# Moving a head-choosing gate into the end of the cross attention ahead of it

**Trace summary.** How to read it: one execution, slowest core, us unless ns; L and a number is a source line. 1 busy time by engine, 2 the same in 40 slices (tenths; PEclk the granted TensorE clock), 3 DMA queues, 4 the chain that set the end, 5 groups by cost and what they waited for, 6 DMA issues and landing times. The chain is left out here.

```text
span 738.7 us, 12022 instructions
## 1 busy us (share of the span) xinstructions
PE 586.2 (79%) x3622; PEld 507.3 (69%) x3623; DVE 497.5 (67%) x960; ACT 292.3 (40%) x536; POOL 312.2 (42%) x261
## 2 busy tenths in 40 slices
PE   4578999964397999999999986777006989989985
PEld 4468888953275898888888874457004878867874
DVE  5598888857406889898889857574702566566562
ACT  2144445412035787787878830223100121111120
POOL 4335344427012443343444312045470295699144
PEclk9699999995599999999999998865556999999998
DMA  6112111100342313222131002833425034044000
GB/s 212 29 34 53 30 28 29 29 1 7 87 116 49 81 43 76 55 63 67 43 87 44 1 1 82 295 104 150 163 101 180 16 147 180 7 161 157 29 14 4
DMA packets 28727, 56.47 MB, mean 76 GB/s; under 512 B 4410, under 2 KB 15675, under 8 KB 26634
## 3 DMA queue, kind: packets, MB, share of 16 engines
q1 hardware_dynamic: 24810, 49.64, 22.4%
q0 software_dynamic: 1776, 4.23, 1.6%
q10 hardware_dynamic: 2096, 2.05, 0.9%
HBM read 31.58 MB, written 8.21 MB: 54 GB/s over the span
## 5 line engine op out<-in xcount | busy, mean ns | idle before, releaser
L880 POOL TENSOR_SCALAR h_p<-h_p,h_rs 128x1024 f32<-128x1024 f32 x64 | 72.1, 1126 | 131.9 <-DVE h_rs L972 131.8
L979 DVE TENSOR_REDUCE h_nmx<-h_psS 128x1 f32<-128x1024 f32 x64 | 78.1, 1221 | 22.3 <-PE h_psS L1070 21.0
L959 DVE TENSOR_TENSOR h_pTl<-h_psT,h_pTh 128x512 fp32r<-128x512 f32 x128 | 81.5, 678 | 4.4 <-ACT h_pTh L907 4.4
L907 ACT CAST h_pTh<-h_psT 128x512 fp32r<-128x512 f32 x128 | 69.3, 590 | 29.6 <-PE h_psT L1030 29.4
L929 ACT ACTIVATE h_p<-h_psS,h_nmx 128x1024 f32<-128x1024 f32 x64 | 72.2, 1128 | 17.7 <-DVE h_nmx L979 17.7
L1041 PE MATMUL h_psO<-h_pTh,h_vs 128*128 128x256 f32 x256 | 70.0, 307 | 3.1 <-DVE h_oT L967 2.3
L308 POOL TENSOR_TENSOR a_p<-a_p,a_rs 128x616 f32<-128x616 f32 x32 | 39.0, 1219 | 74.7 <-DVE a_rs L355 74.7
L1030 PE MATMUL h_psT<-ident,h_p 128*128 128x128 f32 x512 | 67.4, 273 | 1.3 <-DVE h_pTl L959 1.2
L1030 PEld LDWEIGHTS h_psT<-ident,h_p 128*128 128x128 f32 x512 | 59.2, 140 | 11.2 <-issue 3.3
L1041 PE MATMUL h_psO<-h_pTl,h_vs 128*128 128x256 f32 x256 | 63.7, 282 | 0.0
L1500 POOL TENSOR_TENSOR wl<-wst,wh 128x1024 fp32r<-128x1024 f32 (+1 forms) x18 | 56.0, 3110 | 2.7
(11 more groups left out here) (262 smaller groups left out, 1475.0 us busy)
## 6 DMA issues: line engine op xcount, KB each, us to landing
wst<-in_m_w SPq DMA_DIRECT2D x16, 1024.0 KB, 6.0
bias<-in_m_b SPq DMA_DIRECT2D x8, 640.0 KB, 8.8
h_kh<-h_hi SPq DMA_DIRECT2D x32, 128.0 KB, 2.4
h_kl<-h_lo SPq DMA_DIRECT2D x32, 128.0 KB, 2.4
rows<-c_blank SPq DMA_DIRECT2D x1, 3250.0 KB, 18.7
xg<-rows SPq DMA_DIRECT2D x1, 2990.0 KB, 11.1
a_qs<-a_qhi SPq DMA_DIRECT2D x16, 128.0 KB, 2.3
a_qs<-a_qlo SPq DMA_DIRECT2D x16, 128.0 KB, 2.3
```

The source lines that it names most:

```text
L880: pool.tensor_scalar(pr[:, u % 4], pr[:, u % 4], rs[:, u:u + 1], 0.0, ALU.mult, ALU.add).then_inc(pn_ready, 1)
L907: act.copy(pTh[u // QP % 2][:, hf * HK:(hf + 1) * HK, u % QP * P:(u % QP + 1) * P], psT[hf][:]).then_inc(pT_hi, 1)
L959: vec.tensor_tensor(pTl[u // QP % 2][part], psT[hf][:], pTh[u // QP % 2][part], ALU.subtract).then_inc(pT_lo, 1)
L979: vec.tensor_reduce(nmx[:, u:u + 1], psS[u % 2][:], AX.X, ALU.max, negate=True).then_inc(max_ready, 1)
```

**Old kernel.**

- median of three runs: 739.4 us
- the profiled execution: 740.46 us, span 738.7 us
- TensorE matmul busy: 586.2 us (79%)
- VectorE / ScalarE / GpSimd busy: 497.5 / 292.3 / 312.2 us (67 / 40 / 42%)
- mean granted TensorE clock: 0.896

**Task.**

```python
x = x + xattn(layernorm(x), ctx, ctx, mask)        # 16 heads of 16, 77 context rows
# gated self attention: 16 heads of 64, of which 4 are active in each sequence
x_ = layernorm(x)
dist = softmax(mean(x_ @ Wr + br, axis=1))          # [2, 16]
idx = sort(top_k(dist, 4))
Q, K, V = (take heads idx of (x_ @ W + bias) for W in (Wq, Wk, Wv))
x = x + softmax(Q K^T / 8) V @ Wo + bo
x = x + mlp_context(layernorm(x))
x = x + top1_moe(layernorm(x))                      # 8 experts
```

**Patch.** The statistics of a finished tile are taken inside the cross attention's loop, two steps behind. Four tile pairs are normalised after the loop, three more between its last outputs, and the last pair behind the last output; TensorE's transposes of them stand between its last steps, and ScalarE copies them out and sums them. The weights of all 16 heads are loaded into SBUF during the loop, and GpSimd scales the queries' weights and builds constants there. The choice runs with 32 partitions (one per sequence and head) instead of on one, with small matmuls for sums over partitions; chosen heads are copied within SBUF by VectorE and ScalarE, at a register's offset. In the gated attention the first head's projections come first, then batch 0's values; the third projection and batch 1's values follow between the first three softmax steps. The output bias is added to x by GpSimd within the softmax steps, one tile at every fourth.

```diff
...
+                if 1 <= n <= 4:
+                    for k in range(KD):
+                        heads = slice((n - 1) * NA, n * NA)
+                        sp.dma_start(fw[:, k, heads], io["f_w"][:, k, heads]).then_inc(fw_in, 16)
...
             copy_p(end, -2)
+
+            def token_tiles(b, first, last, ps, piece):
+                for k in range(KD):
+                    act.activation(xnT2[:, k, b * S + first * P:b * S + last * P], ps(k), ACT.Identity,
+                                   accum_out=part[:, k, b, piece:piece + 1]).then_inc(gx_sb, 1)
+
+            act.wait_ge(gx_ps, 1)
+            token_tiles(0, 0, CH, lambda k: psS[0][:, k], 0)
             copy_p(end, -1)
+            act.wait_ge(gx_ps, 2)
+            token_tiles(1, 0, CH, lambda k: psS[1][:, k], 0)
             copy_h(end, -1)
+            act.wait_ge(gx_ps, 3)
+            for b in range(B):
+                token_tiles(b, CH, NT - 1, lambda k: psS[k][:, b, 0:(NT - 1 - CH) * P], 1)
+            act.wait_ge(gx_ps, 4)
+            token_tiles(0, NT - 1, NT, lambda k: psT[:, 0, k * P:(k + 1) * P], 2)
...
+                    if isinstance(i, int) and n == NT - 2:
+                        (scale_queries, heads_constants, slot_constants, column_constants)[u]()
+                    if isinstance(i, int) and n == NT - 1 and u == 1:
+                        gate_power(0, 0, CH)
+
+            def gate_power(at, first, last):
+                pool.wait_ge(g_var, at + 1)
+                r = grstd[:, :, first:last]
+                pool.tensor_tensor(r, r, mhalf[:].unsqueeze(2).to_broadcast([P, B, last - first]),
+                                   ALU.pow).then_inc(g_rstd, 1)
...
+                    if u == 3 and n >= 2:
+                        output_stats(i, c - 2)
+                    if u == 3 and isinstance(i, int) and n == NT - 2:
+                        gate_variance(0, CH, CH)
                 return link.n - start
+
+            def output_stats(i, n):
+                at = i * 2 + n
+                vec.wait_ge(x_read, reads(i * 2 + n + 2) + 1)
+                for b in range(B):
+                    vec.bn_stats(final[:, at + b * NF, :], x_all[:, at + b * NT, 0:D])
+
+            def gate_variance(first, seen, last):
+                for b in range(B):
+                    for n in range(first, seen):
+                        ins = vec.bn_aggr(t["mv"][:, b * NT + n, :], final[:, b * NF + n, :])
+                link(ins)
+                vec.tensor_scalar(grstd[:, :, first:last], gmv[:, :, first:last, 1], EPS, None,
+                                  ALU.add).then_inc(g_var, 1)
...
+            def gate_normalise(tiles, first):
                 for j, tile in enumerate(tiles):
...
+                    ins = vec.tensor_scalar(gxn[:, first + j], x_all[:, tile, 0:D], t["mv"][:, tile, 0:1],
+                                            t["rstd"][:, tile:tile + 1], ALU.subtract, ALU.mult)
+                ins.then_inc(gx_ready, 1)
...
+            vec.wait_ge(g_rstd, 1)
+            gate_normalise(range(0, CH), 0)
+            gate_normalise(range(NT, NT + CH), CH)
             add_output(end, -2)
             vec.wait_ge(x_read, reads(NT) + 1)
...
+            gate_variance(CH, NT - 2, NT - 1)
+            vec.wait_ge(g_rstd, 2)
+            vec.wait_ge(gx_ps, 2)
+            gate_normalise([b * NT + n for b in range(B) for n in range(CH, NT - 1)], 0)
             add_output(end, -1)
             vec.wait_ge(x_read, reads(NT) + 2)
...
+            vec.wait_ge(g_rstd, 3)
+            gate_normalise([NT - 1, T - 1], 2 * CH - B)
...
+            vec.tensor_scalar(mean16[:], mean[:].unsqueeze(3).to_broadcast([P, KD, B, H2]), 1.0 / S, None, ALU.mult)
...
+            def transpose_tile(ps, j):
+                for k in range(KD):
+                    ins = pe.transpose(ps(k), gxn[:, j, k * P:(k + 1) * P], ident[:])
+                return ins
+
+            pe.wait_ge(gx_ready, 1)
+            for j in range(CH):
+                ins = transpose_tile(lambda k: psS[0][:, k, j * P:(j + 1) * P], j)
+            ins.then_inc(gx_ps, 1)
             values(end, -1, 0)
             transpose_p(end, -1)
+            pe.wait_ge(gx_ready, 2)
+            for j in range(CH):
+                ins = transpose_tile(lambda k: psS[1][:, k, j * P:(j + 1) * P], CH + j)
+            ins.then_inc(gx_ps, 1)
             values(end, -1, 1)
+            pe.wait_ge(gx_ready, 3)
+            pe.wait_ge(gx_sb, 2 * KD)
+            late = NT - 1 - CH
+            for j in range(B * late):
+                ins = transpose_tile(lambda k: psS[k][:, j // late, j % late * P:(j % late + 1) * P], j)
+            ins.then_inc(gx_ps, 1)
             pe.wait_ge(h_sb, NT)
             pe.wait_ge(x_read, reads(NT) + 1)
             output(end, -1)
...
+            pe.wait_ge(gx_ready, 4)
+            pe.wait_ge(pT_sb, U * NT)
+            for b in range(B):
+                ins = transpose_tile(lambda k: psT[:, b, k * P:(k + 1) * P], 2 * CH - B + b)
+            ins.then_inc(gx_ps, 1)
...
+def choose_heads(nc, top, t, io):
...
+        def copy_head(eng, copy, i):
+            r = eng.value_load(head_col[0:1, i:i + 1], min_val=0, max_val=H2 - 1)
+            copy(whead[:, i], fw[:, :, bass.ds(r, 1), :].rearrange("p k a c -> p k (a c)"))
...
+            act.activation(e[:], dist[:], ACT.Exp, bias=ntop[:], scale=1.0, accum_out=tot[:]).then_inc(exp_done, 1)
+            act.wait_ge(col_ready, 1)
+            for i in range(1, NI, 2):
+                copy_head(act, act.copy, i)
+            link(vec.tensor_tensor(dist[:], psG[:, 0:H2], br[:], ALU.add))
+            vec.tensor_reduce(ntop[:], dist[:], AX.X, ALU.max, negate=True).then_inc(shifted, 1)
...
             link(vec.reciprocal(tot[:], tot[:]))
...
+            link(vec.tensor_scalar(dist[:], e[:], tot[:], None, ALU.mult))
+            link(vec.tensor_tensor(tmp[:], dist[:], own_[:], ALU.mult))
+            link(vec.tensor_reduce(mine[:], tmp[:], AX.X, ALU.add))
+            link(vec.scalar_tensor_tensor(same[:], dist[:], mine[:], under[:], ALU.is_equal, ALU.mult))
+            link(vec.scalar_tensor_tensor(above[:], dist[:], mine[:], same[:], ALU.is_gt, ALU.add))
+            vec.tensor_scalar(act8[:], rank[:].to_broadcast([R, NI]), NA - 0.5, None, ALU.is_lt).then_inc(act_ready, 1)
+            vec.wait_ge(slot_ps, 1)
+            vec.wait_ge(act_ready, 1)
+            vec.scalar_tensor_tensor(pick[:], psE[:, 0:NI], 0.0, act8[:], ALU.is_equal, ALU.mult).then_inc(pick_ready, 1)
+            vec.wait_ge(col_ps, 1)
+            vec.tensor_tensor(head_col[:], psC[:, 0:NI], off[:], ALU.add).then_inc(col_ready, 1)
+            vec.wait_ge(col_ready, 1)
+            for i in range(0, NI, 2):
+                copy_head(vec, vec.tensor_copy, i)
+            vec.wait_ge(bsel_ps, 1)
+            vec.tensor_copy(bqk[:], psB[:, 0, 0:NI])
+            vec.tensor_copy(bv[0:HD2], psB[0:HD2, 1, 0:NI])
+            for k in range(KD):
+                ins = pe.matmul(psG[:, 0:H2], mean16[:, k].rearrange("p b h -> p (b h)"), wr[:, k, :],
+                                start=(k == 0), stop=(k == KD - 1))
...
+            pe.matmul(psE[:, 0:NI], ident[0:R, 0:R], code[:].rearrange("p b s -> p (b s)"), start=True, stop=False)
+            pe.wait_ge(act_ready, 1)
+            pe.matmul(psE[:, 0:NI], below[:].rearrange("p b h -> p (b h)"), act8[:], start=False,
+                      stop=True).then_inc(slot_ps, 1)
+            pe.wait_ge(pick_ready, 1)
+            pe.matmul(psC[:, 0:NI], ramp[:, NI:NI + 1], pick[:], start=True, stop=True).then_inc(col_ps, 1)
+            pe.wait_ge(biasT_sb, 1)
+            pe.matmul(psB[:, 0, 0:NI], biasT[:, 0], pick[:], start=True, stop=True)
+            pe.matmul(psB[0:HD2, 1, 0:NI], biasT[:, 1, 0:HD2], pick[:], start=True, stop=True).then_inc(bsel_ps, 1)
...
+        early = [range(KT + 3 * u - (u > 0), min(KT + 3 * u + 2, 2 * KT)) for u in range(LAG)]
...
+                if u % CH == 1:
+                    pool.tensor_tensor(x_all[:, u // CH, 0:D], x_all[:, u // CH, 0:D], bo[:], ALU.add).then_inc(bo_added, 1)
...
+                if u < LAG:
+                    for j in early[u]:
+                        copy_v(j)
...
+            def project_v(j):
+                b, i = divmod(j, KT)
+                upto(pe, v_sb, j - 1)
...
+            for j in range(KT):
+                project_v(j)
...
+                if u == 0:
+                    for piece in range(2 * KD):
+                        project(2, piece)
+                if u < LAG:
+                    for j in early[u]:
+                        project_v(j)
+                if u == LAG:
+                    pe.wait_ge(v_sb, 2 * KT)
```

More of the change, by code:

```diff
@@ L124, in cross_attention @@
         psQ = ctx.enter_context(nc.psum_tensor("a_psQ", [P, KD, W], F32))
+        xnT2, mean16 = t["xnT"], t["g_mean16"]
+        fw, bias_all = t["fw"], t["g_bias_all"]
+        NF = NT - 2
+        gxn = sb("a_gxn", [P, 2 * CH, D])
```

(218 more changed lines are left out.)

78 lines of the change are left out of this document (14 added, 64 removed).

**Forecast.** It took the stretch between the two attentions as serial, mostly latency: 28 us leave, 8 come back, so 20 us less. It expected 719 us, between 710 and 727, with chances 0.95 faster, 0.03 same, 0.02 slower.

**Effect.** Change in run time: -3.1%.

The kernel after takes 715.4 us (median of five runs, 712.99 to 720.81) against 740.3 us of before: a ratio of 0.9691, 95% interval 0.966 to 0.9722, which is 22.9 us less.

The account below looks back on a forecast made before the run.

Parts of the forecast that it names:

- The stretch is serial: Between the two attentions nothing overlaps and most of the time is latency, so what leaves should come off the end.
- The early pass of the tiles: Last cross-attention output to gate's logits: 23.0 us leave, an estimated 9 remain, about 3 of delay; net 11 us.
- The transposes ahead of the last output: Transposes now ahead of the cross attention's last output delay it by about 3 us.
- the loop pays 1 us: Cross attention's loop: added statistics come just ahead of a 1.06 us wait and cost about 1 us.
- The choice takes 5 us instead of 8.6: Logits to head numbers: about a dozen small operations and two small matmuls should take 5 us, saving 3.5.
- The weights on chip save 2.4 us: Head numbers to first values: the 6.9 us weight fetch becomes register loads and copies of about 4.5 us.
- the values that no longer stand ahead of the projections: Ahead of the first query and key projection: batch 0's values and the scaling, 11.2 us, no longer stand there.
- The cold start moves onto the projections: First projections after the idle wait: they now meet the cold start (same matmuls 9.80 us against 7.07), costing 2 us.
- Batch 1's values and one projection between the first softmax steps: Gated attention's first softmax steps: 9 us of work, TensorE has gaps for half, so 5 us come back.

**Why the prediction was right on the sum, and which step missed its cause.**

The main cause: the serial chain between the two attentions got shorter. From the first of the two outputs behind the cross attention's loop to the scores of the fourth softmax step it took 81.8 us before and 58.0 after, and behind it the two kernels run alike. 14.0 us came out ahead of the gate's logits, about half of them because GpSimd's bias additions no longer hold up VectorE's normalising; 4.3 came out in the choice of heads and 14.0 between head numbers and first projection; 8.5 us came back ahead of the fourth softmax step. So 32.3 us left and 8.5 came back, where the prediction had 28 and 8.

- *The stretch is serial, so what leaves it comes off the end.* It held: the 23.8 us of the stretch stand against 23.9 at the experts' start, and 22.9 by the ratio of the times, where 20 were forecast.
- *The early pass of the tiles brings the logits 11 us forward.* They came 14.0 us earlier, and the cause was half wrong. With the bias addition alone moved into the softmax steps in the kernel before, the logits came 6.6 us earlier and the kernel took 732.3 us (ratio 0.9912); with the pass (normalising, transposing and copying of the tiles) alone put back behind the last output in the kernel after, they came 7.4 us later (721.7 us instead of 715.4). The prediction held that nothing overlaps in this stretch and that most of it is latency. In fact eight of the gate's 16 normalisations took 9.9 us where the other eight took 2.7, since VectorE stood still while GpSimd added the bias beside it. The Trainium skill, "SBUF — State Buffer", section "SBUF: two separate sides", says that GpSimd and a VectorE instruction that is in a two-port mode, or has two inputs in SBUF, compete for a shared port pair: whichever starts first holds it for the whole instruction while the other fully blocks. The trace agrees with the blocking: one normalisation of 5.26 us across two additions of 2.3 us, one of 2.44 us across a third, and 0.65 us at most once they had gone. No run here shows in which mode the normalisations were. That the size still came out near is partly luck: the prediction took out the whole 23.0 us from last output to logits, whatever filled them, and priced only what was left (9 us; 8.1 measured).
- *The transposes ahead of the last output delay it by about 3 us, and the loop pays 1 us.* Too much: the last two outputs are 11.1 us apart instead of 10.3, a delay of 0.8. The loop's added statistics don't show: the output behind the loop starts at 149.35 and 148.54 us in two kernels with the old loop, and between 148.47 and 149.91 in five with the new.
- *The choice takes 5 us instead of 8.6.* From the logits to the head numbers it took 4.1 instead of 8.4, start to start; no run undid this part alone, so it rests on the two traces.
- *The weights on chip save 2.4 us, and the values that no longer stand ahead of the projections 11.2 with the scaling.* Together 14.0. With the weights fetched from HBM and scaled again in the kernel after, the first projection came 3.4 us later behind the head numbers (723.8 us); with batch 0's values put ahead again, 9.5 us later (724.8 us). The remaining 1.1 us are not assigned. The values cost nothing where they are now: with them moved ahead, TensorE stood idle for 9.50 us behind the projections until the queries and keys had been transferred.
- *The cold start moves onto the projections, 2 us.* It held. Two projections took 3.75 and 2.71 us instead of 1.99 and 1.89, and the first scores follow the first projection after 15.0 us instead of 13.0. The three rows below show it: windows of the kernel after (start and end, length), with busy times of TensorE, its weight loads, VectorE, ScalarE and GpSimd, then the granted clock, the DMA share and GB/s.

```profile
169.00:173.20 4.20, 1.68 (x13) 1.07 (x14) 2.03 (x12) 0.66 (x4) 0.00 (x0) 0.50 0.01 2
...
177.30:181.00 3.70, 3.64 (x9) 2.95 (x10) 0.00 (x0) 0.00 (x0) 0.00 (x0) 0.50 0.58 192
...
183.50:190.60 7.10, 7.02 (x33) 5.84 (x31) 0.75 (x1) 3.34 (x9) 0.00 (x0) 1.00 0.88 190
```

The granted clock, the share of its full speed that TensorE was allowed, is 0.50 (1.2 GHz) in the choice, where TensorE was busy for 1.68 of 4.20 us; it is still 0.50 in the first projection, and 1.00 (2.4 GHz) when the values run.

- *Batch 1's values and one projection between the first softmax steps cost 5 us.* They cost 6.5, and that is more than their old place would: with all values ahead of the scores and only the projection behind them, the fourth step came 2.7 us earlier than in the kernel after (712.0 us; the intervals of the two ratios overlap). Between the steps TensorE twice waits 1.09 us for ScalarE, which copies the values out only when it is through with an exponential. So this part of the change is a small loss, by the trace; the times alone don't settle it.

**What to carry to other kernels.**

Before a stretch is priced as latency, compare the longest instruction of a group with its median: normalisations of 5.26 and 2.44 us among fourteen near 0.4 pointed to another engine in the way, and moving that engine's additions alone gave 6.5 us. Work that nothing waits for yet can stand in the shade of a transfer: behind the projections batch 0's values were free, ahead of them the fourth softmax step came 9 us later. Filling the first steps of a pipeline was not free in the same way: batch 1's values made TensorE wait there for ScalarE's copies, twice 1.09 us.

**What was not expected of the hardware.**

A single VectorE instruction of 0.41 us was stretched to 5.26 us across two GpSimd additions of 2.3 us that ran back to back; it did not get in between them. The kernel after still has such a place further on: four normalisations of the same size take 5.43 us beside two GpSimd subtractions, where four others just before took 1.38. No run has moved those subtractions.

```profile
472.13 1.38 DVE L1336 TENSOR_SCALAR xg<-x_all,c_mv,c_rstd 128x256 f32<-128x256 f32 x4 [1.12 <-POOL c_rstd L1253]
...
477.82 5.43 DVE L1336 TENSOR_SCALAR xg<-x_all,c_mv,c_rstd 128x256 f32<-128x256 f32 x4 [1.12 <-POOL c_rstd L1253]
```

```profile
477.76 4.70 POOL L1259 TENSOR_TENSOR wl<-wst,wh 128x1024 fp32r<-128x1024 f32 x2
```

The bias additions, now one tile of 0.74 us at every fourth softmax step, cost nothing there that the trace shows: from the fourth step's scores to the first sum behind the attention it took 208.6 us in both kernels.
